# Four row broadcasts issued from ScalarE's queue, the exp table loaded behind the last gelu, and new instruction lists

## What was changed

SyncE's four broadcasts are issued by ScalarE, at places in its list. `warm_exp`, which touches the exp table, stands right behind `networks_second_out(1)`, the last gelu; before, it stood far down the list, and `attention_exps(0)` was the first step to load that table. The lists of all engines are new from there on (the same steps, in another order), and the fillers are 10 where they were 13. The cut diff has the head of each list; the rest of the lists changes in the same manner, by steps that move a few places.

```diff
 # SyncE
-            def load_bias0():
-                sp.dma_start(bias[0][:, :], d["bias0"].broadcast_to((P, H))).then_inc(in_bias0, 16)
...
             load_piece(0)
+            load_group(0)
             load_small()
+            load_piece(1)
+            load_group(1)
             load_kernels(0)
+            load_piece(2)
+            load_piece(3)
             load_x(0)
-            load_piece(1)
-            load_piece(2)
-            load_group(0)
-            load_piece(3)
-            load_bias0()
-            load_group(1)
             load_x(1)
+            load_group(2)
+            load_group(3)
             load_piece(4)
             load_kernels(1)
...
 # GpSimd
             split_low(0)
             split_low(1)
             mixed_bias(0)
+            scale_weights_rest(0)
             split_low(2)
...
 # ScalarE
+            def load_bias0():
+                act.dma_start(bias[0][:, :], d["bias0"].broadcast_to((P, H))).then_inc(in_bias0, 16)
...
             networks_second_out(0)
+            split_high(0)
             networks_first_out(1)
-            split_high(0)
             networks_second_out(1)
+            warm_exp()
+            attention_exps(0)
+            load_bias0()
             split_high(1)
-            attention_exps(0)
+            mixed_bias_high(0)
             attention_exps(1)
-            mixed_bias_high(0)
...
 # VectorE
+            largest_weights(0)
             attention_less_largest(0)
             attention_shares(0)
-            attention_less_largest(1)
+            weight_scales(0)
             keep_attention(0)
-            largest_weights(0)
+            largest_weights(1)
             first_diagonal(0)
             first_diagonal(1)
+            attention_less_largest(1)
+            mixed_bias_low(0)
             attention_shares(1)
...
 # TensorE
-            warm_up(2)
+            warm_up(1)
             attention_logits(0, free=(net_act[1], 0, 4))
-            warm_up(2)
+            warm_up(3)
+            turn_attention(0, free=None)
+            warm_up(1)
+            repeat_attention(0, free=(att_dve[0], 0, 5))
+            warm_up(1)
             attention_logits(1, free=(att_dve[0], 0, 2))
-            turn_attention(0, free=None)
-            warm_up(2)
-            repeat_attention(0, free=(att_dve[0], 0, 5))
-            warm_up(2)
             mix_first(0, free=None)
             mix_first(1, free=None)
-            warm_up(3)
+            warm_up(2)
             turn_attention(1, free=(diag0_ok, 0, 2))
             warm_up(2)
             cond_turned(0, 0, free=(att_dve[1], 0, 3))
             repeat_attention(1, free=(att_dve[1], 0, 7))
-            context(free=(bd_ok, 0, 2))
+            turn_weights(0, 0)
+            turn_weights(0, 1)
+            turn_weights(1, 0)
             hidden_logits(0, 0, free=(rep_ok, 0, 2))
...
```

More of the change, by code:

```diff
@@ L646, in _ @@
             gated(1, 3)
+            split_low(15)
             gated(2, 3)
@@ L881, in _ @@
             logits_low(0, 2)
-            keep_weights(2, 1)
             phases(1)
-            keep_weights(3, 0)
-            scale_weights(5)
+            input_high(1, 0)
             exps(0, 2)
-            keep_weights(3, 1)
+            split_high(8)
             phases_high(1)
-            split_high(8)
+            keep_weights(4, 0)
+            split_high(9)
+            hidden_high(0, 2)
+            keep_weights(4, 1)
             scale_weights(6)
[L891 to L895, removed]
+            split_high(10)
+            mixed_bias_high(1)
+            keep_weights(5, 0)
+            load_rmsw()
             convolved(1)
-            keep_weights(5, 0)
             keep_weights(5, 1)
+            scale_weights(7)
+            scale_weights(8)
+            logits_low(1, 0)
             keep_weights(6, 0)
-            scale_weights(7)
-            logits_low(1, 0)
             keep_weights(6, 1)
-            scale_weights(8)
-            scale_weights(9)
             exps(1, 0)
-            split_high(10)
             keep_weights(7, 0)
             keep_weights(7, 1)
+            input_high(1, 1)
             hidden_high(1, 0)
-            input_high(1, 1)
+            scale_weights(9)
             keep_weights(8, 0)
@@ L934, in _ @@
             input_high(1, 2)
-            split_high(11)
+            scale_weights(12)
+            whole_weights(12, 0)
             quantised_input(0)
             logits_low(1, 2)
-            scale_weights(12)
+            split_high(11)
+            split_high(12)
             phases(3)
-            whole_weights(12, 0)
+            whole_weights(12, 1)
+            squares(1)
+            whole_weights(12, 2)
+            phases_high(3)
             exps(1, 2)
-            squares(1)
-            phases_high(3)
-            whole_weights(12, 1)
             silu(0, 0)
-            whole_weights(12, 2)
-            split_high(12)
+            scale_weights(13)
             silu(1, 0)
-            scale_weights(13)
+            quantised_input(1)
+            convolved(3)
             silu(2, 0)
-            convolved(3)
             silu(3, 0)
-            quantised_input(1)
+            hidden_high(1, 2)
             whole_weights(13, 0)
-            hidden_high(1, 2)
             whole_weights(13, 1)
@@ L1428, in _ @@
             residual(0, 3)
+            weight_scales(13)
+            norm_weighted(1)
             router01_pick(1, 2)
-            norm_weighted(1)
+            gate_scaled(0, 0)
+            mean_square(1)
             up_scaled(0, 0)
-            gate_scaled(0, 0)
-            weight_scales(13)
-            mean_square(1)
             phases_low(3)
             round_input(1)
+            up_scaled(1, 0)
             gate_scaled(1, 0)
-            up_scaled(1, 0)
             router01_weigh(1, 2)
+            largest(0, 0)
             gate_scaled(2, 0)
+            largest(1, 0)
             up_scaled(2, 0)
-            largest(0, 0)
             gate_scaled(3, 0)
-            largest(1, 0)
-            up_scaled(3, 0)
             largest_weights(14)
             weight_scales(14)
-            gate_scaled(0, 1)
+            up_scaled(3, 0)
             hidden_low(1, 2)
             keep_scales(1)
+            gate_scaled(0, 1)
             largest(2, 0)
+            largest(3, 0)
             up_scaled(0, 1)
-            largest(3, 0)
+            input_low(1, 3)
+            residual(1, 2)
             product_scale(0)
-            input_low(1, 3)
-            up_scaled(1, 1)
-            residual(1, 2)
             gate_scaled(1, 1)
-            largest(0, 1)
+            norm_weighted(2)
             router01_pick(1, 3)
-            norm_weighted(2)
-            up_scaled(2, 1)
             mean_square(2)
             gate_scaled(2, 1)
+            up_scaled(1, 1)
+            round_input(2)
+            up_scaled(2, 1)
+            gate_scaled(3, 1)
+            largest(0, 1)
             largest(1, 1)
-            round_input(2)
+            up_scaled(3, 1)
             router01_weigh(1, 3)
-            gate_scaled(3, 1)
-            up_scaled(3, 1)
+            gate_scaled(0, 2)
             largest(2, 1)
-            gate_scaled(0, 2)
+            up_scaled(0, 2)
             hidden_low(1, 3)
@@ L1475, in _ @@
             down_scaled(0)
-            up_scaled(0, 2)
+            gate_scaled(1, 2)
             residual(1, 3)
-            gate_scaled(1, 2)
             up_scaled(1, 2)
+            gate_scaled(2, 2)
             norm_weighted(3)
-            gate_scaled(2, 2)
             up_scaled(2, 2)
+            largest(0, 2)
             mean_square(3)
-            largest(0, 2)
             input_low(3, 0)
+            gate_scaled(3, 2)
+            largest(1, 2)
             round_input(3)
-            gate_scaled(3, 2)
+            router3_pick(0)
             up_scaled(3, 2)
-            router3_pick(0)
-            largest(1, 2)
             largest(2, 2)
+            gate_scaled(0, 3)
+            largest(3, 2)
+            product_scale(2)
             up_scaled(0, 3)
-            largest(3, 2)
-            gate_scaled(0, 3)
-            product_scale(2)
             router3_weigh(0)
@@ L1499, in _ @@
             up_scaled(1, 3)
-            gate_scaled(2, 3)
             up_scaled(2, 3)
             hidden_low(3, 0)
-            largest(0, 3)
+            gate_scaled(2, 3)
             input_low(3, 1)
             up_scaled(3, 3)
-            largest(1, 3)
+            largest(0, 3)
             gate_scaled(3, 3)
             router3_pick(1)
+            largest(1, 3)
             largest(2, 3)
@@ L1863, in _ @@
             turn_x(0, free=None)
+            turn_weights(2, 1)
             base(0, 1, 0, free=(x_ok[0], 0))
+            turn_weights(3, 0)
+            turn_phases(0, free=(xt_ok, 0))
+            mix(2, free=(bd_ok, 0, 3))
             base(0, 1, 1)
-            turn_phases(0, free=(xt_ok, 0))
             base(0, 1, 2)
+            base(0, 1, 3)
+            turn_weights(3, 1)
```

(70 more changed lines are left out.)

235 lines of the change are left out of this document (110 added, 125 removed).

## What the kernel has to compute

```python
x = x + L0_ffn(L0_cond(x, cond))   # att = softmax(MLP with 2 gelus(cond)); per sample mix of channels; linear + LoRA top-2
x = x + L1_ffn(L1_cond(x, cond))   # grouped conv of 9 taps + context + bias; linear + LoRA top-2
x = x + L2_ffn(L2_cond(x, cond))   # mix; rmsnorm; int8-like quantised gate/up, silu, down (1376 wide)
x = x + L3_ffn(L3_cond(x, cond))   # mix; linear + LoRA by a map of experts

def L0_cond(x, e):                 # L2_cond and L3_cond alike, with their own weights
    h = gelu(gelu(e @ W0 + b0) @ W1 + b1)
    att = softmax(h @ W2 + b2)                       # 8 kernels for each sample
    return einsum('boi,bih->boh', einsum('bk,koi->boi', att, weight), x) + (att @ bias_k)[:, :, None]
```

## Baseline

| | before |
|---|---|
| median of 3 runs | 155.87 us (155.34 to 157.05) |
| profiled execution, its time | 156.32 us |
| its span (slowest core; all cores) | 154.6 us (151.3 to 154.6) |
| TensorE matmul busy | 137.1 us, 89% |
| VectorE / ScalarE / GpSimd busy | 113.4 / 100.5 / 76.0 us |
| share of the chain that ended last: TensorE / DMA / VectorE / ScalarE | 52% / 13% / 12% / 11% |
| granted TensorE clock | 0.998 to 1.000 on all cores |

### Profiler output for the unedited kernel

How to read it: one execution, slowest core, us unless ns; L and a number is a source line. 1 busy time by engine, 2 the same in 40 slices (tenths; PEclk the granted TensorE clock), 3 DMA queues, 4 the chain that set the end, 5 groups by cost and what they waited for, 6 DMA issues and landing times.

```text
span 154.6 us, 2797 instructions; the slowest of 8 cores (151.3 to 154.6 us)
## 1 busy us (share of the span) xinstructions
PE 137.1 (89%) x809; PEld 99.6 (64%) x809; DVE 113.4 (73%) x393; ACT 100.5 (65%) x211; POOL 76.0 (49%) x85
## 2 busy tenths in 40 slices
PE   0482999999999999989995899987999999999991
PEld 0441659698788888848574576753576677668770
DVE  6001827699597978789997998798989969728561
ACT  3136603539999998659399789797985966741310
POOL 5044565572985845323141675454694474194300
PEclk9999999999999999999999999999999999999999
DMA  4989999966875401883866894685040074001023
GB/s 43 211 202 262 159 315 344 323 237 155 211 280 142 170 0 33 239 240 81 233 71 160 247 211 98 111 189 158 0 93 0 0 38 130 0 0 68 2 92 115
DMA packets 21554, 21.88 MB, mean 142 GB/s; under 512 B 11680, under 2 KB 14051, under 8 KB 21539
## 3 DMA queue, kind: packets, MB, share of 16 engines
q1 hardware_dynamic: 21539, 21.70, 56.1%
HBM read 18.11 MB, written 1.06 MB: 124 GB/s over the span
## 4 chain that ended last, share of the span: by engine, by line
PE 52%; DMA 13%; DVE 12%; ACT 11%; SPq 5%; issue 4%; POOL 1%; DVEq 0%; ACTq 0%; POOLq 0%
PE X L1826 6%; DMA wd<-whole 6%; DMA wslot<-in_w 4%; PE YA L315 4%; PE X L1681 3%; DMA late<-in_wd 3%; PE YA L316 3%; PE YA L317 3%; PE G L1788 3%; PE U L1788 3%; ACT wgu L718 3%; PE HB L1741 3%; PE X L1560 2%; DVE down_am L1064 2%; PE YB L315 2%
## 5 line engine op out<-in xcount | busy, mean ns | idle before, releaser
L524 POOL TENSOR_TENSOR w_both<-wslot,w_both 128x648 fp32r<-128x648 f32 (+1 forms) x12 | 19.1, 1603 | 15.3 <-ACT w_both L704 15.3
L575 POOL TENSOR_TENSOR late<-gu 128x344 f32<-128x344 f32 x16 | 14.7, 921 | 13.8 <-ACT gu L817 10.1
L560 POOL TENSOR_TENSOR x<-x,bias 128x512 f32<-128x512 f32 x12 | 15.4, 1292 | 3.9 <-PE X L1681 3.9
L1788 PE MATMUL G<-wgu,q_t 128*128 128x344 bf16 x64 | 12.0, 309 | 2.2 <-DVE gu L1301 2.2
L1788 PE MATMUL U<-wgu,q_t 128*128 128x344 bf16 x64 | 11.9, 309 | 0.4 <-DVE gu L1314 0.4
L704 ACT ACTIVATE w_both<-wslot 128x648 fp32r<-128x648 f32 (+1 forms) x12 | 8.7, 741 | 4.0 <-DMA wslot<-in_w 2.2
L315 PE MATMUL YA<-w_both,c_hi 128*128 128x512 f32 x24 | 11.2, 465 | 0.0
L315 PE MATMUL YB<-w_both,c_hi 128*128 128x512 f32 x24 | 11.1, 462 | 0.0
L1826 PE MATMUL X<-wd,q_t 128*128 128x512 bf16 (+1 forms) x44 | 10.8, 380 | 0.0
L751 ACT ACTIVATE c_hi<-X 128x512 fp32r<-128x512 f32 x8 | 4.8, 598 | 9.3 <-PE X L1681 7.8
L817 ACT ACTIVATE gu<-gu,s 128x344 f32<-128x344 f32 x16 | 9.2, 577 | 2.2 <-DVE gu L1301 2.2
(11 more groups left out here) (258 smaller groups left out, 410.1 us busy)
## 6 DMA issues: line engine op xcount, KB each, us to landing
wslot<-in_w SPq DMA_DIRECT2D x8, 324.0 KB, 6.7
late<-in_wgu SPq DMA_DIRECT2D x10, 256.0 KB, 7.7
wgu_s<-scales SPq DMA_DIRECT2D x4, 344.0 KB, 8.7
wslot<-in_w SPq DMA_DIRECT2D x4, 328.0 KB, 4.1
wgu_s<-in_wgu SPq DMA_DIRECT2D x5, 256.0 KB, 9.2
x<-in_x SPq DMA_DIRECT2D x4, 256.0 KB, 7.6
bias<-in_bias SPq DMA_DIRECT2D x3, 256.0 KB, 4.3
wslot<-in_b SPq DMA_DIRECT2D x3, 256.0 KB, 7.5
```

Source lines behind the costliest of these rows:

```text
L524: g.tensor_tensor(lo, wslot[n % WSLOTS][:, 0:w], hi.bitcast(fp32), ALU.subtract).then_inc(w_lo_ok, 1)
L560: g.tensor_tensor(x[:, t, :], x[:, t, :], bias[l][:, :], ALU.add).then_inc(xb_ok[l], 1)
L575: g.tensor_tensor(hh[t % 2][:, c * ICH:(c + 1) * ICH], gu[:, c % 2, 1, :], gu[:, c % 2, 0, :], ALU.mult).then_inc(h_ok, 1)
L1788: last = mm(bank[b][:, 0:ICH], q_t[t % 2][:, k, :], wgu[:, k, at:at + ICH], start=(k == 0), stop=(k == KH - 1))
```

## Forecast, written ahead of the run

It took TensorE to set the pace from 24 us (122.6 of 130.6 us busy), and a chain of small steps the head. Sum: 155.9 - 1.5 (head) - 0.5 (lists) + 0.2 (broadcasts) = 154.1 us, range 151.3 to 156.9.

## Timing with the edit

New time over old: 1.038, so slower.

| | before | changed |
|---|---|---|
| median | 156.09 us (155.34 to 157.05, 4 runs) | 162.43 us (161.40 to 164.45, 4 runs) |
| ratio, 95% interval | | 1.038 (1.029 to 1.047): slower |
| span of the slowest core (all cores) | 154.6 us (151.3 to 154.6) | 160.9 us (154.7 to 160.9) |
| time of the profiled execution | 156.32 us | 162.66 us |

The account below looks back on a forecast made before the run.

Parts of the forecast that it names:

- The head: First 15 us: exponentials could run 3.0 us earlier, near 13 after VectorE's wait; the chain gains 1.5 us.
- Group 0: Head: 512 KB for VectorE's two maxima, queued behind piece 0, come near 11.4 us, so the subtraction starts near 12.7.
- strongest rival: Group 0 or x tile 0 lands 3 us later, VectorE stands before the subtraction: 157.8 us; slower by over 1%: 0.17.
- the landing of weight piece 0: Head: piece 0 taken to land at 8.5 us, as shown by ScalarE's split; group 0 queues behind it.
- The broadcasts: Four broadcasts moved from SyncE (0.66 us issue each) to ScalarE, costing it about 2.6 us in all.
- mostly in slack: ScalarE's about 2.6 us for issuing the four broadcasts was said to fall mostly in slack.
- 0.2 us off at best: Transfers brought forward by moving the four broadcasts to ScalarE were to save 0.2 us at best.
- the sign of its words: The broadcasts' 0.2 us was worded as time off, but the sum has + 0.2.
- The new lists: From 24 us: they can only fill about 8 us of idle time between stages, mostly put back by waiting; counted as 0.5 us.

Follow-up runs that it names:

- the new tail alone: Kernel before, with the change's VectorE, TensorE and GpSimd lists from 76 us and ScalarE's from the second last whole weights; SyncE and broadcast as before: 158.8 us, ratio 1.019.
- the head alone: Kernel before, with only the exp table load right behind the last gelu and the first exponentials ahead of the split of weight piece 1: 157.35 us, ratio 0.998.
- the old tail on the changed kernel: Changed kernel with late bias3 broadcast, SyncE's end order and the compute lists behind 76 us as before: 162.33 us, only the fastest comparable, no ratio.

## Afterwards

### Why the prediction was wrong

The prediction was 154.1 us, faster by 1.1%. Measured were 162.43 us, slower by 3.8% (2.9 to 4.7).

**The main cause.** All of the loss that the runs resolve comes from what the change does behind 76 us: put alone on the old kernel it costs 4.1% (3.3 to 4.9). It has two parts of about equal size. The first is the first product tile coming late: ScalarE issues the broadcast of `bias3` amid the transposes of the down weights, and SyncE has three issues ahead of that tile's transpose. These two, with small moves in SyncE's list before them, add 2.2 points on top of the new lists, and undone in the changed kernel they give back 1.8 (1.038 to 1.020). The broadcast alone, put at that place in the old kernel, costs 2.4% (1.6 to 3.1). The second is the new order of the compute lists behind 76 us, 1.9% (1.2 to 2.6) alone.

**The head: right on the engine, wrong on what comes behind it.** The prediction took 1.5 us off the end, because the exp table is loaded behind the last gelu and the exponentials no longer wait for a weight piece. They did start earlier, at 11.85 us instead of 13.70 by the median over the cores, and the first turned condition 1.7 us earlier (19.4 for 21.1 us). The failed step is to carry that gain to the end unchanged. The next stretch became 2.3 us longer: between 24 and 52 us TensorE stood idle for 1.9 us on every core, where it had been 0.2 to 0.8, in holes of 1.2 us near 41 and 0.7 us near 47 us. Both are ended by VectorE, and shortly before each one of its instructions lies beside a product of GpSimd and takes 1.8 us, where others of the two kinds take 0.15 and 0.35 (timeline of the changed kernel, core 1; so on all eight cores):

```profile
39.58 1.80 DVE L1075 TENSOR_SCALAR wscale<-wam 128x2 f32<-128x2 f32 x1
...
39.77 1.58 POOL L508 TENSOR_TENSOR w_both<-wslot,w_both 128x648 fp32r<-128x648 f32 x1
...
42.51 0.47 PE L315 MATMUL YA<-b_hi,hwt_hi 128*128 128x512 f32 x1 [1.18 <-DVE hwt_lo L1242]
...
46.91 1.78 DVE L1174 SCALAR_TENSOR_TENSOR hw<-keep,rinv,hidden 128x128 f32<-128x128 f32 x1
...
48.74 0.33 PE L1764 MATMUL HB<-ident,hw 128*128 128x128 f32 x1 [0.71 <-DVE hw L1174]
```

So by 53 us the changed kernel was 0.6 us behind the old one, by 76 us 0.9 us ahead, and by 92 us, where the transposes of group 13 start, 0.1 us behind. Two kernels with the same tail agree: with all of the change behind 76 us the ratio is 1.041 with the old head and 1.038 with the new one, where 1.7 us would be 1.1 points; the intervals are 0.9 points wide to each side and don't exclude a part of it. Moving only the table load and the exponentials in the old kernel left the time at 0.998 (0.991 to 1.005), but it brought the first turned condition only 0.3 us forward: VectorE stood at the maxima of weight group 0, whose data came at 15.2 us.

Group 0, which the prediction saw land at 11.4 us, landed at 9.8 in the changed kernel, so its strongest rival, VectorE standing ahead of the subtraction, didn't come about. It had taken ScalarE's split at 8.54 us for the landing of weight piece 0, but that row shows no wait for a load; the piece had landed at 7.0. The slower time came from elsewhere.

**The broadcasts: priced as issue time.** The prediction called the cost of issuing "mostly in slack" and saw 0.2 us off at best for transfers brought forward; its sum then adds these 0.2 us, and with the sign of its words would give 153.7. An issue costs ScalarE 0.37 us, even less than thought. The failed step is that a transfer costs only its issue. In the old list `bias3` went out behind the last product's transpose, at 124 to 128 us; now it goes out at 92 to 96 us, beside a transpose whose buffer ScalarE waits for. That transpose took 3.9 to 5.7 us instead of 2.5 to 2.8 on all eight cores, and with the broadcast moved behind, 2.4. The Trainium skill ("DMA: Bandwidth & Descriptors", Issuing engines are not separate DMA queues) says that DMAs of the scalar, sync and gpsimd engines run on the same 16 DMA engines and interleave; the trace agrees that a queue of its own didn't keep the broadcast apart. The runs don't show whether the transpose was ordered behind it or only shared the engines with it.

**SyncE's list: not priced at all.** The order of the last transposes was in the change, but the sum has no term for it. Part 2 of group 14, the last to be ready, now stands ahead of parts 1 and 0, and a weight piece and the scales follow; the product's transpose starts 2.78 us after its step on ScalarE instead of 1.37. With this order alone put back the ratio fell from 1.038 to 1.028.

**The new lists: a gain of 0.5 us assumed, a loss of 1.9% measured** (alone on the old kernel, 158.8 us against 156.35). TensorE was busy 50.1 of 54.6 us in the last stage, so there was little to win and every displaced step could make a hole. Three stretches between fixed steps became longer. ScalarE squares tile 2 ahead of the whole product, 0.66 us. The last product tile comes 0.86 us later with the new tail alone: of this about 0.1 us is the order (three of its four maxima now stand behind the last scaled chunk, where two did), and the rest is an instruction of VectorE's router that takes 0.97 us instead of 0.23 beside a GpSimd product. And the hidden transpose of tile 2 waits 0.86 us, with TensorE idle, for the hidden weights of VectorE, an instruction that takes 1.35 us instead of 0.35 where GpSimd's sum of the bias starts 0.07 us before it and not 0.34 us after; it is so on all eight cores of every kernel with the new tail. This makes the stretch before the last hidden logits 3.96 us instead of 2.89, of which 0.2 is only moved from the stretch before. By these readings the larger part of this loss, 1.6 us, is not the order of one engine's list but which of VectorE's instructions now lie beside GpSimd's. The three come to 2.6 us, and on the chip the new tail alone cost 2.45; none of them was moved alone, and the sizes are read from stretches.

**The clock: a price not foreseen.** The hole that the late transpose makes in TensorE is answered by a lower clock on some cores. Core 5 of the changed kernel, TensorE's timeline and the table of the same time:

```profile
101.71 0.40 PE L317 MATMUL YB<-w_both,c_lo 128*128 128x512 f32 x1
105.18 1.30 PE L1788 MATMUL U<-wgu,q_t 128*128 128x344 bf16 x4 [3.08 <-DVE gu L1314]
```

```profile
core 5: us, PE busy (x) PEld busy (x) DVE busy (x) ACT busy (x) POOL busy (x), PEclk, DMA share, GB/s
...
102.00:104.00 2.00, 0.11 (x1) 0.00 (x0) 1.17 (x7) 2.00 (x4) 0.90 (x1) 1.00 0.23 49
104.00:106.00 2.00, 0.82 (x4) 0.43 (x5) 1.84 (x9) 2.00 (x3) 0.78 (x2) 0.59 0.57 87
106.00:108.00 2.00, 2.00 (x11) 1.30 (x10) 1.65 (x3) 1.66 (x3) 1.15 (x2) 0.50 0.79 227
```

TensorE stood for 3.1 us, and then a group of four matmuls took 1.30 us that took 0.75. Six of the eight cores, with holes of 1.2 to 1.5 us there, had no such stretch and are still slower than before (154.7 to 158.7 us, before 151.3 to 154.6), so this is an addition on the slowest core and not the cause: with all of the change behind 76 us on the old kernel seven of eight cores had a granted clock of 0.999 or more, and it was 4.1% slower all the same.

### What to carry to other kernels

A gain at the head of a kernel counts only if the engines behind it keep up; here 1.7 us won at 21 us were lost by 53 us, so follow it from one fixed step to the next. When an engine is busy for longer with the same steps (here VectorE, 121.4 us for 113.4), look which of its instructions grew and what ran beside them: here it was GpSimd each time, and a shift of 0.4 us between the two made or unmade a hole of 0.86 us. A transfer moved to another queue is priced by what is in flight when it starts, most of all when an engine waits for that transfer's neighbour, not by its issue time. In a stage where the pacing engine is over 90% busy, each step moved in a queue that runs in order is a possible hole: look for the steps whose result somebody waits for (here the product's transpose and the whole product) and see that nothing was put ahead of them.

### What the runs showed of the hardware

- A plain broadcast of 256 KB issued from ScalarE's queue at about the time of a DMA transpose from SyncE's (right ahead to 0.9 us behind) stretched that transpose from between 2.4 and 2.8 us to between 3.9 and 6.3 us, and it landed behind the broadcast. On two cores with SyncE's order back the broadcast came 0.92 and 0.95 us behind instead; that transpose took 2.4 us, and the next one, issued after the broadcast, 4.4. With the broadcast moved behind, one core of eight had it beside a transpose of a product, which took 6.9 us; on the eight cores of the changed kernel it took 3.5. Without the broadcast the same transpose took up to 3.0 us with the head alone, up to 3.1 with the new tail alone, and up to 4.0 with the old tail on the changed kernel.
- VectorE instructions of 0.15 to 0.35 us took 0.97 to 1.8 us when they ran beside a GpSimd tensor_tensor, and ended within 0.35 us behind a GpSimd instruction (90 of 90 long ones in the changed kernel). GpSimd 0.07 us ahead of the start gave 1.35 us on all eight cores, 0.34 us behind it 0.35 us.
- An ACT_TABLE_LOAD of 1.28 us directly behind the last user of the other table took nothing but its own time: the next activation followed after 0.02 us.
- A hole of 2.0 to 3.9 us in TensorE near 100 us was followed on all eight cores of the old kernel with the early broadcast by half the clock for 3.4 or 6.8 us. Not every such hole was: one of 2.4 us near 119 us, on core 2 of the changed kernel with the broadcast late, left the clock at full.
